# One VectorE comparison for the node one-hots of an octet, in place of eight

## The edit

`which_node` compares the numbers 0 to 127 with the node number that each edge's row carries in its last column. Before, it does so with one `tensor_scalar` for each of the eight tiles: a bfloat16 row of numbers against one float32 value of each partition. After, it is one `tensor_tensor` over all eight tiles: the float32 row of numbers, repeated for each tile, against the float32 column, repeated along the row. The output is the same bfloat16 tensor, and the semaphore is raised once, as before.

```diff
                 dve.wait_ge(back_in[s], 16 * (k // PL + 1))
                 if k >= EH:
                     dve.wait_ge(added, k - EH + 1)
-                for t in range(OCT):
-                    last = nc.vector.tensor_scalar(of_node[k % EH][:, t, :], count_bf[:, :], back[s][:, t, F:FW], None,
-                                                   ALU.is_equal)
-                last.then_inc(of_node_made, 1)
+                nc.vector.tensor_tensor(of_node[k % EH][:, :, :],
+                                        count_f[:, :].rearrange("p (t n) -> p t n", t=1).to_broadcast([P, OCT, P]),
+                                        back[s][:, :, F:FW].to_broadcast([P, OCT, P]), ALU.is_equal).then_inc(of_node_made, 1)
```

## The program it belongs to

```python
h = relu(layernorm(x))
radial = sum(edge_attr ** 2)
e = silu(concat(h[src], h[dst], radial) @ We1 + be1)
e = silu(e @ We2 + be2)
e = e * sigmoid(e @ Wa + ba)
agg = segment_sum(e, src, nodes)
out = x + silu(concat(h, agg) @ Wn1 + bn1) @ Wn2 + bn2
```

## The kernel as it stood

| | before |
|---|---|
| median of three runs | 715.25 us |
| profiled execution, its own time | 720.78 us |
| its span | 719.0 us |
| mean granted TensorE clock | 0.934 |
| VectorE busy | 500.4 us (70%), 1456 instructions |
| GpSimd busy | 445.5 us (62%), 467 instructions |
| TensorE matmuls busy | 470.0 us (65%), 6523 instructions |
| ScalarE busy | 227.9 us (32%), 430 instructions |

### Profiler output for the unedited kernel

One profiled execution on the slowest core, in us unless ns is written; L12 is line 12 of the kernel. 1 busy time (PEld: TensorE's weight loads), 2 busy tenths in 40 slices (PEclk: granted clock), 3 DMA queues, 4 the chain that ended last, 5 costly groups with the idle time before them and its releaser, 6 DMA issues.

```text
span 719.0 us, 19276 instructions
## 1 busy us (share of the span) xinstructions
PE 470.0 (65%) x6523; PEld 378.8 (53%) x6523; DVE 500.4 (70%) x1456; ACT 227.9 (32%) x430; POOL 445.5 (62%) x467
## 2 busy tenths in 40 slices
PE   0563365554117786768776868876777787767775
PEld 0423333322116665656665757765666666656654
DVE  5773566664014888867867688786898899878871
ACT  2221100001013434424433434343443444433332
POOL 5303567777777777777777777777777777700000
PEclk9999999999999899978998888899899999999978
DMA  5731758773243434343333244433344222031001
GB/s 156 252 105 38 241 189 247 219 217 72 75 124 91 90 102 100 76 113 89 96 97 89 62 120 101 96 93 109 78 105 107 85 71 70 29 90 46 2 2 45
DMA packets 65749, 75.31 MB, mean 105 GB/s; under 512 B 26172, under 2 KB 40010, under 8 KB 65647
## 3 DMA queue, kind: packets, MB, share of 16 engines
q1 hardware_dynamic: 42565, 39.42, 23.6%
q10 hardware_dynamic: 9770, 20.70, 7.9%
q0 software_dynamic: 13312, 13.87, 6.1%
HBM read 38.24 MB, written 35.70 MB: 103 GB/s over the span
## 4 chain that ended last, share of the span: by engine, by line
POOL 47%; issue 19%; PE 16%; DVE 8%; DMA 5%; ACT 2%; SPq 2%; POOLq 0%; DVEq 0%; ACTq 0%
POOL binned L671 47%; PE acc L1270 2%; PE z_ps L1261 2%; PE za_ps L1244 2%; PE za_ps L1252 2%; DMA binned<-rows,row_of 1%; PE acc L1127 1%; DMA b_table<-ab_parts 1%; DMA arena<-in_src_dram 1%; SPq L491 1%; DMA back<-binned 1%; ACT e L761 1%; DVE bench L1013 1%; PE z_ps L1259 1%; DVE bench L901 1%
## 5 line engine op out<-in xcount | busy, mean ns | idle before, releaser
L671 POOL DMA_INDIRECT binned<-rows,row_of x416 | 428.7, 1030 | 174.1 <-issue 165.2
L1202 PE MATMUL p_ps<-window,onehot 122*128 122x65 bf16 x416 | 59.0, 212 | 117.3 <-issue 55.3
L1013 DVE TENSOR_SCALAR bench<-count_bf,back 128x128 bf16<-128x128 bf16 x560 | 100.3, 265 | 32.1 <-DMA back<-binned 32.1
L747 ACT COPY rows<-p_ps 128x260 f32<-128x260 f32 x104 | 39.2, 377 | 257.9 <-DMA binned<-rows,row_of 147.3
L1202 PEld LDWEIGHTS p_ps<-window,onehot 122*128 122x128 bf16 x416 | 44.4, 108 | 131.7 <-issue 109.7
L1022 DVE TENSOR_TENSOR bench<-za_ps,back 128x512 f32<-128x512 f32 x70 | 48.3, 690 | 63.6 <-PE za_ps L1244 58.0
L1261 PE MATMUL z_ps<-we,e 128*128 128x128 f32 x560 | 91.7, 313 | 0.0
L761 ACT ACTIVATE e<-za_ps,be_col 128x512 f32<-128x512 f32 x70 | 48.1, 688 | 125.0 <-PE za_ps L1252 125.0
L1261 PEld LDWEIGHTS z_ps<-we,e 128*128 128x128 f32 x560 | 77.1, 213 | 17.9 <-issue 17.9
L1270 PE MATMUL acc<-message,bench 128*128 128x64 bf16 x560 | 69.6, 204 | 20.3 <-DVE message_low L1050 20.2
L1244 PE MATMUL za_ps<-ab_parts,bench 125*128 x1680 | 71.1, 205 | 11.5 <-issue 6.9
(11 more groups left out here) (189 smaller groups left out, 738.4 us busy)
## 6 DMA issues: line engine op xcount, KB each, us to landing
back<-binned SPq DMA_DIRECT2D x70, 260.0 KB
dst_bc<-dst_rows SPq DMA_DIRECT2D x104, 112.0 KB
binned<-rows,row_of POOLq DMA_INDIRECT x416
window<-b_table SPq DMA_DIRECT2D x104, 42.0 KB
binned<-zeros ACTq DMA_DIRECT2D x1, 3900.0 KB, 14.5
binned<-zeros ACTq DMA_DIRECT2D x1, 3380.0 KB, 13.5
binned<-zeros ACTq DMA_DIRECT2D x1, 3120.0 KB, 12.8
binned<-zeros ACTq DMA_DIRECT2D x1, 2860.0 KB
```

The lines of the kernel that those rows point to most:

```text
L671: nc.gpsimd.indirect_dma_start(out=binned[g][:, :], out_offset=bass.IndirectOffsetOnAxis(ap=row_of[g][:, t:t + 1], axis=0), in_=rows[c % R ...
L1013: last = nc.vector.tensor_scalar(of_node[k % EH][:, t, :], count_bf[:, :], back[s][:, t, F:FW], None, ALU.is_equal)
L1202: nc.tensor.matmul(p_ps[:, j * FW:(j + 1) * FW], onehot[s][0:K1, edges], window[s][0:K1, HI * F:PF + 1], start=(j == 0), stop=False)
```

## On the chip

New time over old: 1.0256, so slower.

| | before | after |
|---|---|---|
| median | 717.37 us (4 runs) | 736.52 us (4 runs) |
| ratio, 95% interval | | 1.0256 (1.0191 to 1.0321) |
| span of the profiled execution | 719.0 us | 736.3 us |
| VectorE busy, instructions | 500.4 us, 1456 | 488.3 us, 966 |
| GpSimd busy, instructions | 445.5 us, 467 | 464.3 us, 467 |

A forecast was written before the change was run, and what follows sets the result against it. The prediction took GpSimd's scatters to bound the kernel until 626 us. From 715.25 us it added 17 for scatters held up and took off 3.5 for VectorE time given back: 729 us, range 718 to 738.

The forecast's parts named there:

- What sets the pace: Until 626 us GpSimd's 416 scatters limit the kernel; VectorE only behind the last scatter and at some bin ends.
- The length of the new instruction: Two SBUF float32 inputs over 1,024 elements: about 1.22 us, occupying VectorE for 1.14 after an overlap of 0.08.
- The hold: A scatter beginning inside a two-input VectorE operation is held up, by its rest less 0.12 us; short one-hots hold none.
- What scatters lose before the change: Over the kernel, 29 us lost to four two-input VectorE operations an octet, 0.10 us each.
- The sum: Whole kernel: 715.25 + 17 - 3.5 = 729 us, from scatter delay and VectorE time given back.
- The size of the hold: New instruction delays scatters 0.45 us an octet in some 48 octets: 21 us, about 17 if they fall into step.
- The formula: Scatter delay per octet from window 1.10 us and pitch about 1.33: 1.10 x 1.10 / 2 / 1.33 = 0.45 us.
- VectorE's gain: 0.16 us back an octet; nine octets behind the last scatter, about 13 in other stretches: 22 x 0.16 = 3.5 us.
- The number: Forecast time of the changed kernel: 729 us, range 718 to 738; chance of slower by over 1% 0.78.

## Review

### Why the prediction held, and where it missed

The kernel got slower by 2.6% (1.0256, 1.0191 to 1.0321; 736.52 us against 717.37). The main cause: the new comparison has both its inputs in SBUF and takes 1.22 us, and an indirect-DMA scatter of GpSimd that starts while such an instruction runs waits for its end. GpSimd's scatters set the pace for most of the kernel, and together they grew from 428.7 to 446.7 us. With an equally long instruction of one SBUF input in its place (writing zeros) the kernel took 715.57 us and the scatters 423.6; with the same zeros written from two inputs, 735.56 us and 443.9. These two runs differ by 20 us, and in the operation too; but a `tensor_tensor` with one input in PSUM (the sum with the rows read back) held none of the 24 scatters that started in it before the change, and a `tensor_tensor` of the same shape with both in SBUF (the weighing) held 29 of 36.

- *What sets the pace.* The prediction took GpSimd's scatters as the limit up to 626 us. Right: VectorE has 12.1 us of work less and waits 16.5 us longer ahead of one of its steps alone, and the last scatter starts 18.7 us later.
- *The length of the new instruction.* Put at 1.22 us and an occupation of 1.14; measured 1.217, and the next operation starts 1.14 later (606.20 to 607.34 us).
- *The hold.* The prediction had it from one scatter of 1.37 us beside VectorE's timeline: a scatter that begins inside a two-input operation waits for its end. Right, and the rule (end of the two-input instruction, less the start of the scatter, less 0.13 us) meets 58 of 59 scatters that start in the new instruction. The eight short one-hots of before, which the prediction took as holding nothing, let 59 of 61 pass. The Trainium skill, "SBUF — State Buffer", section "Who interferes with whom", states that a DVE instruction with two SBUF inputs contends with a GpSimd instruction that reads SBUF; these runs agree, with 56 of 59 held. The same section infers that descriptor generation isn't stalled by `tensor_tensor`; here the GpSimd instruction of an indirect DMA is held by it. Its row numbers lie in SBUF; that it is their reading that waits isn't shown.
- *What scatters lose before the change.* The prediction put all 29 us down to four two-input operations of an octet. These are 23.4 us of it; the `dst` one-hots are 1.1, and the rest lies beside the ranking of the edges and other steps ahead of the first octet, up to 171 us. The sum didn't use this split.
- *The size of the hold.* This is one of the two terms that were mis-sized. 0.45 us in each of 48 octets gave 21 us, less something for falling into step: 17. Measured are 29.3 us in 59 scatters, 0.50 each, as nearly all of the 61 octets beside scatters are hit and not 48. From that go 11.3 us that all other instructions hold less than before, where the prediction took off 4: 18.0 remain. The sum came out close because two errors of 8 and 7 us cancel, and that is luck. The formula took scatters to start at random, and they don't: the weighing step lets a held scatter go so that the next starts 0.50 us into the one-hots, in 39 of 61 octets. There the single instruction holds it for 0.59 us and the next for 0.07. Before, the eight short one-input ones hold nothing, and the next two are held for 0.10 and 0.19 by message steps. In the octets in step that is 0.66 against 0.29. The two that are held before, and the message steps that hold them:

```profile
606.76 1.05 POOL L671 DMA_INDIRECT binned<-rows,row_of  x1 [0.30 <-issue]
608.12 1.15 POOL L671 DMA_INDIRECT binned<-rows,row_of  x1 [0.30 <-issue]
```

```profile
606.30 0.68 DVE L1043 SCALAR_TENSOR_TENSOR message<-att,e 128x512 f32<-128x512 f32 x1
...
607.74 0.69 DVE L1050 TENSOR_TENSOR message_low<-message_left 128x512 bf16<-128x512 f32 x1
```

- *The same formula fails where it isn't lucky.* For the new comparison split into two instructions of four tiles each it gave 722 to 730 us; the kernel took 717.98. For eight two-input instructions of one tile it gave a hold of 0.08 us an octet and 720 to 728 us; the kernel took 746.16. There the held scatters push the next ones into the message steps, and eight scatters were held across several VectorE instructions, for 8.9 us, which the rule of one instruction doesn't give. Following each start from the hold before it gave, ahead of the run, 734 to 742 us for a split of six tiles and two, which took 737.74; random starts gave 722 to 730.
- *VectorE's gain.* This is the other mis-sized term: 3.5 us were taken off for 22 octets where VectorE was said to set the pace, nine of them behind the last scatter. The chain of waits of the kernel before doesn't bear this out: VectorE is 8.8 of its 44 us around 385 to 429, 5.6 of 33 around 545 to 578 and 11.5 of the 92 behind the last scatter, against 15.5, 15.4 and 53.0 for TensorE, and the one-hots are 5.4 us of the chain in all. The stretch behind the last scatter got shorter by 1.2 us in the profiled executions; the rest doesn't show. With the one-input instruction of the same length the kernel is 2.9 us faster than before (715.57 against 718.49), but there the scatters are 5.1 us shorter as well, so the gain of VectorE's shorter work isn't shown apart.
- *The number.* The sum was 13.5 us above the 715.25 that it started from (17 less 3.5); measured is 19.2 above 717.37, the median of before with one more run. Of the 5.7 us between the two, 1.0 is the scatters (18.0 in place of 17), about 2.3 what VectorE didn't give back, and 1.9 that the two medians lie further apart than the two profiled spans (17.3 us). This last split is arithmetic on single profiled executions, no more.

### What to carry to other kernels

Where GpSimd issues indirect DMAs on the path, look at the number of SBUF inputs and the length of every VectorE instruction that runs beside them: eight short one-input instructions of 1.49 us together were better than one two-input instruction of 1.22 us. Lay the two engines' timelines side by side and work forward from one hold to the next start, since estimates from random starts missed their ranges by 4, 8 and 18 us here. If a long two-input instruction can't be avoided, the place where it is cut can be worth as much as its length: 4 + 4 tiles took 718.0 us, 6 + 2 took 737.7. Cutting it fine isn't safe either: eight two-input instructions took 746.2.

### What the runs showed of the hardware

- A scatter (indirect DMA of 128 rows) that starts within a VectorE instruction with two SBUF inputs ends 0.83 us past that instruction's end; undisturbed it takes 0.96.
- The wait mostly ends with that one instruction even when another two-input one follows at once (1.02 us for a scatter that met the first of two halves 0.49 us into it, and the rule of one instruction fits 59 of 60 such scatters). Not always: beside eight two-input instructions of 0.28 us, seven of 60 scatters, all of them started in the sixth, were held 1.0 to 1.1 us, to the end of the message instruction behind the eight.
- A `tensor_reduce` of 1.21 us and a `tensor_tensor` with one input in PSUM held none of the scatters that started in them (56 and 24), nor did the short bfloat16 `tensor_scalar` ones in 59 of 61 cases. A `tensor_scalar` with a row of 512 int16 elements (0.34 us) held 5 of 23, so one SBUF input isn't a promise.
- VectorE and GpSimd, which wait for nothing of one another in that stretch that the profile shows (each scatter follows the last by 0.30 us, put down to issue), fell into a fixed step through such holds: the same offset of about 0.50 us in 28 to 43 of some 60 octets, whatever the form of the one-hots.
